# x and the output bias added in the feed-forward buffer during the last heads, an adding gather, one VectorE addition per output tile, eight banks

**Profile.** One profiled execution on the slowest core, in us unless ns is written; L12 is line 12 of the kernel. 1 busy time (PEld: TensorE's weight loads), 2 busy tenths in 40 slices (PEclk: granted clock), 3 DMA queues, 4 the chain that ended last, 5 costly groups with the idle time before them and its releaser, 6 DMA issues. The chain is left out here.

```text
span 1551.4 us, 39552 instructions
## 1 busy us (share of the span) xinstructions
PE 1452.7 (94%) x13111; PEld 472.1 (30%) x13111; DVE 1254.9 (81%) x2719; ACT 1270.4 (82%) x1574; POOL 359.3 (23%) x457
## 2 busy tenths in 40 slices
PE   6997999999999899989999899989998999999997
PEld 3553222222222222222222222222222222233225
DVE  5777899798888788878888788878887888888607
ACT  4653179899999899989999799979998999999980
POOL 5986036100110031100110031001100211000707
PEclk9998589899999999999999999989999999999998
DMA  6544201311322122211322132223211123110416
GB/s 219 177 131 153 53 2 38 77 46 46 66 66 49 45 55 55 61 29 52 66 62 50 44 66 66 49 51 65 62 47 33 44 61 62 35 38 17 115 27 208
DMA packets 83528, 104.17 MB, mean 67 GB/s; under 512 B 31301, under 2 KB 65749, under 8 KB 82530
## 3 DMA queue, kind: packets, MB, share of 16 engines
q1 hardware_dynamic: 67104, 66.89, 16.8%
q0 software_dynamic: 10512, 29.44, 7.6%
q10 hardware_dynamic: 5682, 4.95, 1.2%
HBM read 71.93 MB, written 24.42 MB: 62 GB/s over the span
## 5 line engine op out<-in xcount | busy, mean ns | idle before, releaser
L1179 ACT ACTIVATE probs<-st_ps 128x1024 f32<-128x1024 f32 x1024 | 1018.4, 1038 | 29.6 <-PE st_ps L1403 13.4
L1206 DVE TENSOR_REDUCE chunk_max<-wide_ps 128x1 f32<-128x512 f32 x1276 | 847.6, 686 | 182.3 <-PE wide_ps L1389 171.9
L1418 PE MATMUL o_ps<-probs,vh 128*32 128x256 f32 x8192 | 664.7, 397 | 34.8 <-issue 18.2
L1403 PE MATMUL st_ps<-q_st,k_st 51*128 51x512 f16 x2048 | 643.4, 388 | 0.0
L1389 PE MATMUL wide_ps<-k_st,q_st 48*128 48x512 f16 x1276 | 468.3, 396 | 8.2 <-DVE chunk_max L1206 2.3
L1145 ACT ACTIVATE apart_abs<-wide_ps 128x512 f32<-128x512 f32 x384 | 232.7, 606 | 132.8 <-PE wide_ps L1389 108.4
L1389 PE MATMUL wide_ps<-f_st,q_st 48*128 48x512 f16 x768 | 304.7, 398 | 8.8 <-DVE chunk_max L1206 7.0
L1418 PEld LDWEIGHTS o_ps<-probs,vh 128*32 128x32 f32 x8192 | 162.3, 108 | 393.2 <-issue 331.4
L1212 DVE CUSTOM_DVE_ANT_0 fold_sum<-wide_ps,apart_abs 128x512 bf16<-128x512 f32 x384 | 261.6, 681 | 5.5 <-PE wide_ps L1389 3.2
L1389 PEld LDWEIGHTS wide_ps<-k_st,q_st 48*128 48x128 f16 x1276 | 115.6, 93 | 323.5 <-issue 201.3
L1087 POOL COPY vh<-v_sb 128x256 f32<-128x256 f32 x32 | 12.5, 396 | 807.7 <-ACT o_acc L1165 804.4
(11 more groups left out here) (141 smaller groups left out, 762.5 us busy)
## 6 DMA issues: line engine op xcount, KB each, us to landing
q_st<-qk_parts SPq DMA_DIRECT2D x192, 64.0 KB, 2.6
k_st<-qk_parts SPq DMA_DIRECT2D x192, 64.0 KB, 2.6
qk_parts<-parts SPq DMA_DIRECT2D x16, 512.0 KB, 3.0
ffn_sorted<-y_tile SPq DMA_DIRECT2D x40, 128.0 KB, 2.0
xn<-xn_sb SPq DMA_DIRECT2D x8, 512.0 KB, 4.0
o_t<-o_acc SPq DMA_DIRECT2D x128, 32.0 KB
rden_t<-rden SPq DMA_DIRECT2D x32, 128.0 KB, 2.6
out_dram<-y_sb SPq DMA_DIRECT2D x32, 128.0 KB, 2.7
```

The costliest lines, as they stand in the source:

```text
L1179: nc.scalar.activation(probs[kt % P_BUFS][:, half * (L // 2):(half + 1) * (L // 2)], st_ps[half][:], ACT.Exp, scale=scale).then_inc(exp_do ...
L1206: nc.vector.tensor_reduce(maxima[:, qt, j:j + 1], wide_ps[k % WIDE][:], AX_X, ALU.max).then_inc(wide_read, 1)
L1403: mm = nc.tensor.matmul(st_ps[half][:, c * 512:(c + 1) * 512].rearrange("p (c q) -> p c q", c=2), k_st[u][HALF:HALF + RA, kt * P:(kt + 1) ...
L1418: last = nc.tensor.matmul(o_ps[VW * c:VW * (c + 1), half * OQ:(half + 1) * OQ], vh[u][:, kt, :], probs[kt % P_BUFS][:, q:q + OQ], start=(k ...
```

**Starting point.**

| what | value |
|---|---|
| median of 3 runs | 1547.37 us (1546.26 to 1548.03) |
| profiled execution: its own time, its span | 1553.24 us, 1551.4 us |
| PE (TensorE matmul) busy | 1452.7 us, 94% of the span |
| ACT (ScalarE) busy | 1270.4 us, 82% |
| DVE (VectorE) busy | 1254.9 us, 81% |
| POOL (GpSimd) busy | 359.3 us, 23% |
| read from HBM, written | 71.93 MB, 24.42 MB |
| start of the output stage's first matmul | 1509.03 us |

**Reference program.**

```python
# x: (2, 2048, 256) float32; 16 heads of 16 dimensions; 8 experts of 256 x 256
xn = layernorm(x)
qkv = xn @ w_qkv + b_qkv                       # q, k with rotary embedding
w = softmax(einsum('bhqd,bhkd->bhqk', q, k / sqrt(16)))
o = einsum('bhqk,bhkd->bhqd', w, v)            # (2, 16, 2048, 16) -> (2, 2048, 256)
attn = o @ w_out + b_out
idx = argmax(xn @ sign(tile_sigs).T, axis=-1)  # one expert per token
ffn = (xn @ W[idx]) + b[idx]
out = x + attn + ffn
```

**Modification.** x is loaded into ffn_sb (the v_sb buffer) in four parts during slot 29, GpSimd adds the output bias to each part there, and the gather of the feed-forward rows adds to what stands in the buffer instead of overwriting it. Stage c has no loads of x, no GpSimd additions and one VectorE addition per tile. It has eight PSUM banks (four before) and eight output tiles (eight before). The last normalisation signals each quarter of the sequence by itself, the last head's denominators are moved by ScalarE's queue, and the last reciprocal is taken ahead of tile 3 (tile 6 before).

```diff
@@ -185,12 +185,18 @@
     nc.vector.reciprocal(rden[a][:], den[a][:]).then_inc(rden_done, 1)
 
 
-def move_o(sp, slot, o_acc, o_t, den, o_moved):
+def move_o(sp, slot, o_acc, o_t, o_moved):
 
     a, first, g = slot % 2, slot % GROUP_HEADS * DH, slot // GROUP_HEADS
     for c in range(QC):
         sp.dma_start(o_t[first:first + DH, g, c * 512:(c + 1) * 512], o_acc[a][VW * c:VW * c + DH, :]).then_inc(o_moved[a], 16)
-        sp.dma_start(den[a][VW * c:VW * (c + 1), :],
+
+
+def move_den(engine, slot, o_acc, den, o_moved):
+
+    a = slot % 2
+    for c in range(QC):
+        engine.dma_start(den[a][VW * c:VW * (c + 1), :],
                      o_acc[a][VW * c + DH:VW * c + DH + 1, :].rearrange("a (p n) -> a p n", p=VW)).then_inc(o_moved[a], 16)
 
 
@@ -205,7 +211,7 @@
         sp.wait_ge(rden_in, 16 * slot)
     if slot >= GROUP_HEADS:
 
-        sp.wait_ge(normed, slot // GROUP_HEADS)
+        sp.wait_ge(normed, slot // GROUP_HEADS * QC)
     sp.dma_start(rden_t[first:first + DH, :], rden_dram[slot].partition_broadcast(DH)).then_inc(rden_in, 16)
 
 
@@ -215,9 +221,8 @@
     for a in range(2):
         pool.wait_ge(o_moved[a], 16 * MOVES * GROUP_HEADS // 2 * (g + 1))
     for c in range(QC):
-        last = nc.gpsimd.tensor_tensor(o_t[:, g, c * 512:(c + 1) * 512], o_t[:, g, c * 512:(c + 1) * 512],
-                                       rden_t[:, c * 512:(c + 1) * 512], ALU.mult)
-    last.then_inc(normed, 1)
+        nc.gpsimd.tensor_tensor(o_t[:, g, c * 512:(c + 1) * 512], o_t[:, g, c * 512:(c + 1) * 512],
+                                rden_t[:, c * 512:(c + 1) * 512], ALU.mult).then_inc(normed, 1)
 
 
 def stage_a(nc, x, w_qkv, b_qkv, w_out, b_out, sigs_t, bqk_cols, rope, ident, swap, rank, dispatch, token_id,
...
                 o_moved, rden_done, rden_out, rden_in, normed, rden_dram, onehot, ident_sb, ident_h,
             dispatch_sb, id_sb, q_st, k_st, f_st, stack_in, vh, shift, ones, before, chunk_max, exp_scale):
     SHIFT = SHIFTS * KT
+    X_AT = SLOTS - 3
+    X_PARTS = 4
+    XT = TILES // X_PARTS
+    x_tiles = x.rearrange("b (t p) d -> p (b t) d", p=P)
...
@@ -1065,9 +1076,14 @@
                 for c in ffn_tiles(slot - 1, i, u):
                     store_ffn(i - 1, c)
                 sp.wait_ge(o_read, slot)
-                move_o(sp, slot - 1, o_acc, o_t, den, o_moved)
+                move_o(sp, slot - 1, o_acc, o_t, o_moved)
+                move_den(sp, slot - 1, o_acc, den, o_moved)
                 if slot + HEAD_BUFS - 1 < SLOTS:
                     load_slot(slot + HEAD_BUFS - 1)
+                if slot == X_AT:
+                    sp.wait_ge(vh_done, SLOTS)
+                    for g in range(X_PARTS):
+                        sp.dma_start(ffn_sb[:, g * XT:(g + 1) * XT, :], x_tiles[:, g * XT:(g + 1) * XT, :]).then_inc(x_back[g], 16)
                 spread_rden(sp, slot - 1, rden, rden_t, rden_dram, rden_done, rden_out, rden_in, normed)
                 if slot + 1 < SLOTS:
                     load_shift(slot + 1, (slot + 1) % HEAD_BUFS)
@@ -1120,12 +1136,16 @@
                 if done and done % GROUP_HEADS == 0:
                     normalise(pool, nc, done // GROUP_HEADS - 1, o_t, rden_t, o_moved, rden_in, normed)
 
-            pool.wait_ge(vh_done, SLOTS)
+            for g in range(X_PARTS):
+                own = ffn_sb[:, g * XT:(g + 1) * XT, :]
+                pool.wait_ge(x_back[g], 16)
+                nc.gpsimd.tensor_tensor(own, own, bout_row[:].unsqueeze(1).broadcast_to([P, XT, D]), ALU.add).then_inc(biased_x, 1)
             for c in range(2):
                 pool.wait_ge(y_stored[c], 16 * (1 + NT // 2))
+            pool.wait_ge(biased_x, X_PARTS)
             for n in range(TILES):
-                nc.gpsimd.indirect_dma_start(ffn_sb[:, n, :], None, y_dram,
-                                             bass.IndirectOffsetOnAxis(row_of[:, n:n + 1], 0)).then_inc(back_in, 16)
+                nc.gpsimd.indirect_dma_start(ffn_sb[:, n, :], None, y_dram, bass.IndirectOffsetOnAxis(row_of[:, n:n + 1], 0),
+                                             compute_op=ALU.add).then_inc(back_in, 16)
             pool.wait_ge(back_in, 16 * TILES)
 
...
@@ -1517,74 +1537,50 @@
             values(SLOTS - 1, HEAD_BUFS - 1, KT - 1, 1)
 
 
-def stage_c(nc, x, out, o_t, rden_t, o_acc, den, rden, o_moved, rden_done, rden_out, rden_in, normed, rden_dram,
-            ffn_sb, wout_sb, bout_row):
-    BUFS = 4
+def stage_c(nc, out, o_t, rden_t, o_acc, den, rden, o_moved, rden_done, rden_out, rden_in, normed, rden_dram, rest_sb, wout_sb):
+    BUFS = 8
     with ExitStack() as ctx:
-        def sb(name, shape, dt=F32):
-            return ctx.enter_context(nc.sbuf_tensor(name, shape, dt))
-
         def sem(name):
             return ctx.enter_context(nc.semaphore(name))
 
-        x_sb = [sb(f"xc_sb{i}", [P, D]) for i in range(2 * BUFS)]
-        part_sum = [sb(f"part_sum{i}", [P, D]) for i in range(BUFS)]
-        y_sb = [sb(f"y_sb{i}", [P, D]) for i in range(2 * BUFS)]
+        y_sb = [ctx.enter_context(nc.sbuf_tensor(f"y_sb{i}", [P, D], F32)) for i in range(BUFS)]
         y_ps = [ctx.enter_context(nc.psum_tensor(f"y_ps{i}", [P, 512], F32)) for i in range(BUFS)]
-        x_in = [sem(f"xc_in{i}") for i in range(2 * BUFS)]
-        y_out = [sem(f"y_out{i}") for i in range(2 * BUFS)]
+        y_out = [sem(f"y_out{i}") for i in range(BUFS)]
         y_mm = sem("y_mm")
-        sum_done = sem("sum_done")
-        xb_done = sem("xb_done")
         y_done = sem("y_done")
-        x_rows = x.rearrange("b (t p) d -> (b t) p d", p=P)
         out_rows = out.rearrange("b (t p) d -> (b t) p d", p=P)
 
-        TURN = 2 * BUFS
         LAST = SLOTS - 1
+        GROUPS_DONE = (SLOTS // GROUP_HEADS - 1) * QC
         block = ctx.enter_context(nc.Block())
 
         @block.sync
         def _(sp):
-            def load(n):
-                sp.dma_start(x_sb[n % TURN][:], x_rows[n]).then_inc(x_in[n % TURN], 16)
-
-            def store(n):
-
-                sp.wait_ge(y_done, n + 1)
-                sp.dma_start(out_rows[n], y_sb[n % TURN][:]).then_inc(y_out[n % TURN], 16)
-
-            move_o(sp, LAST, o_acc, o_t, den, o_moved)
+            move_o(sp, LAST, o_acc, o_t, o_moved)
             spread_rden(sp, LAST, rden, rden_t, rden_dram, rden_done, rden_out, rden_in, normed)
             for n in range(TILES):
-                store(n)
-                if n + TURN < TILES:
-                    load(n + TURN)
-            for c in range(TURN):
-                sp.wait_ge(y_out[c], 16 * TILES // TURN)
+                sp.wait_ge(y_done, n + 1)
+                sp.dma_start(out_rows[n], y_sb[n % BUFS][:]).then_inc(y_out[n % BUFS], 16)
+            for c in range(BUFS):
+                sp.wait_ge(y_out[c], 16 * TILES // BUFS)
 
         @block.scalar
         def _(act):
-            for n in range(TURN):
-                act.dma_start(x_sb[n][:], x_rows[n]).then_inc(x_in[n], 16)
+            move_den(act, LAST, o_acc, den, o_moved)
 
         @block.gpsimd
         def _(pool):
-            for n in range(TILES):
-                if n == TURN:
-                    normalise(pool, nc, LAST // GROUP_HEADS, o_t, rden_t, o_moved, rden_in, normed)
-                pool.wait_ge(x_in[n % TURN], 16 * (n // TURN + 1))
-                nc.gpsimd.tensor_tensor(x_sb[n % TURN][:], x_sb[n % TURN][:], bout_row[:], ALU.add).then_inc(xb_done, 1)
+            normalise(pool, nc, LAST // GROUP_HEADS, o_t, rden_t, o_moved, rden_in, normed)
 
         @block.tensor
         def _(pe):
             for n in range(TILES):
                 b, t = divmod(n, KT)
-                if n == KT:
-                    pe.wait_ge(normed, SLOTS // GROUP_HEADS)
+                if b and t % (KT // QC) == 0:
+                    pe.wait_ge(normed, GROUPS_DONE + t // (KT // QC) + 1)
                 if n >= BUFS:
 
-                    pe.wait_ge(sum_done, n - BUFS + 1)
+                    pe.wait_ge(y_done, n - BUFS + 1)
                 for k in range(KD):
                     last = nc.tensor.matmul(y_ps[n % BUFS][:, 0:D], o_t[:, b * KD + k, t * P:(t + 1) * P], wout_sb[:, k, :],
                                             start=(k == 0), stop=(k == KD - 1))
@@ -1592,29 +1588,14 @@
 
         @block.vector
         def _(dve):
-            def add_ffn(n):
+            for n in range(TILES):
+                if n == 3:
+                    take_rden(dve, nc, LAST, LAST % HEAD_BUFS, den, rden, o_moved, rden_done, rden_out)
                 dve.wait_ge(y_mm, n + 1)
                 if n >= BUFS:
 
-                    dve.wait_ge(y_done, n - BUFS + 1)
-                nc.vector.tensor_tensor(part_sum[n % BUFS][:], y_ps[n % BUFS][:, 0:D], ffn_sb[:, n, :],
-                                        ALU.add).then_inc(sum_done, 1)
-
-            def add_x(n):
-                dve.wait_ge(sum_done, n + 1)
-                dve.wait_ge(xb_done, n + 1)
-                if n >= TURN:
-
-                    dve.wait_ge(y_out[n % TURN], 16 * (n // TURN))
```

(21 more changed lines are left out.)

**Effect.** The kernel needs nearly the same time, 0.38% less.

The changed kernel took 1540.51 us (median of 20 runs, 1533.95 to 1547.29), the kernel before 1546.32 us (median of 20 runs, 1540.84 to 1551.23). The ratio is 0.9962, with a 95% interval of 0.9948 to 0.9975: faster by 5.8 us, somewhat over half of the 10.9 us forecast.

The account below looks back on a forecast made before the run. TensorE bounds the heads, so the gain lies in the output stage: 1509.0 us plus 28.2 us of tiles plus about 3 us ends at 1540.2 us, 11.2 us less than 1551.4 us; expected 1536.5 us, range 1532.5 to 1542.5 us.

Parts of the forecast that it names:

- TensorE would run through 32 tiles at 0.88 us: Output stage: TensorE runs without pause, 28.2 us from 1509.0 to 1537.2 us; last addition and store add about 3 us.
- one reason, GpSimd's additions and the normalisation between them: Old output stage: GpSimd adds bias, breaks off for normalisation (2.85 us wait, 4.92 us work), catches up over 8.98 us.
- stores having SyncE's queue to themselves: Output stage after the change: SyncE's queue carries only stores; no separate time given.
- for VectorE slowed by GpSimd while it searches: Attention heads: an allowance of 0.5 us for GpSimd's moved work slowing VectorE.
- 35 us of slack: Adding gather in the heads: still fits at half pace, with 35 us to spare; old issues ended at 1473 us.
- bytes moving at half the pace: Adding gather in the heads: may move its bytes at half the pace, yet fit, as the DMA share was 0.40.
- the 2.7 us at which the prediction saw the gather hold the output stage back: Gather: over 2.7 us per tile instead of 1.2, ending after 1520 us; time about 1552 us; chance of slower 0.07.
- GpSimd's additions were put at 26 us: Bias additions moved into the heads: 32 tile sizes at 0.82 us each, 26 us.
- not 259: x loads moved into the heads: 4 MB from about 1403 us, some 16 us at 259 GB/s.
- an end near 1432 us: Heads: GpSimd's additions done near 1432 us, just when the gather could start before, at 1433.3 us.

Follow-up runs that it names:

- the kernel with both edits: Kernel before, with the output bias left out and the 24 later x loads issued by ScalarE's queue: 1538.14 us, ratio 0.9955.

**Why the prediction was right about the end and wrong about the heads.**

**The main cause of the measured 5.8 us.** The forecast was 1536.5 us, 10.9 us less than before; measured were 1540.51 us and 5.8 us less. Behind the 5.8 us stand two effects of opposite sign. The output stage, freed of x and the bias, fell from 42.4 to 30.6 us. The bias additions that were moved into the heads collided with one small VectorE operation and gave back 3.4 us in slot 29 of the trace, and about 5 us by the medians: the changed kernel stands at 0.9962 of the kernel before (0.9948 to 0.9975), with the bias left out it stood at 0.9927 (0.9903 to 0.9951), and with only the last quarter of the additions held behind that operation, the output whole, at 0.9929 (0.9908 to 0.9951). The trace's 3.4 us lies inside what these intervals allow; whether the loss is larger than that in most executions was not measured. The two stretches together make 8.5 us, some 2.7 us more than the medians, and that difference stays open.

**The output stage: right in its sum.** It was forecast that TensorE would run through 32 tiles at 0.88 us with about 3 us behind, 31.2 us in all and 11.2 us less. It ran through in 27.9 us, with 2.6 us behind, 30.6 us in all and 11.9 us less, at the full clock; the pause of 6.5 us and the reduced clock after it were gone.

**Why it was long before: only half right.** The prediction named one reason, GpSimd's additions and the normalisation between them; it did count on stores having SyncE's queue to themselves, but priced nothing for it. With these additions alone left out, the old output stage still took 39.9 us, since SyncE's queue issued a store and a load of x each 1.0 us. With the loads alone put on ScalarE's queue it took 41.8 us, since GpSimd's order was still there. With both it took 36.2 us: the first store, issued 10.4 us into the stage, held back VectorE and through four full banks TensorE (2.58 us), and the last normalisation ended 18.6 us into the stage, just as TensorE had caught up. The change removed all of these, which is why the sum held though the reason was incomplete; that much was luck, since the one reason named was worth 2.5 us by itself; what each part of the change beyond the first two gave was not measured.

**The heads: the step that failed.** The prediction allowed 0.5 us "for VectorE slowed by GpSimd while it searches". The searches themselves were not slowed. What was hit was one operation, a tensor_scalar, of 128x16 elements, float32 to float16, both in SBUF, which makes the shift of the next head: 2.58 us instead of 0.17 us. It waited until GpSimd's four additions, one run from 1402.03 to 1420.10 us, were over; the last of them was under way when it began. VectorE began nothing else before 1420.05 us, so the PSUM banks of the search stayed full, TensorE stood still for 2.53 us, and its granted clock then fell to 0.50 for a stretch of 2 us, between 0.78 and 0.87. A term of 0.5 us was 3.4 us. With the bias left out slot 29 took 40.55 us, as before the change, instead of 43.93 us, and so it did with all the additions made and only the last quarter held until VectorE had finished the shift. The Trainium skill, "SBUF — State Buffer", section "Who interferes with whom", has VectorE and GpSimd share a pair of ports as an exclusive lock: a tensor_scalar can take it in its two-port modes, an instruction with two SBUF inputs contends with a GpSimd instruction that reads SBUF, and a tensor_reduce never contends; "Whoever issues first gets the shared pair for the whole instruction". The trace agrees in which operations are hit: the tensor_scalar was stretched, a tensor_reduce of SBUF just ahead of it took its usual 0.20 us and one of PSUM its 0.68 us. In the old output stage, with GpSimd's additions out and the loads of x on ScalarE's queue, additions with two SBUF inputs took 1.15 us beside GpSimd's multiplications and 0.41 us without them. These got in once per GpSimd instruction, about 1.4 us apart, as the quoted sentence has it. The tensor_scalar did not: with the bias added in 32 instructions of 0.76 us instead of four of 4.6 us, it took 6.57 us and ended at 1422.34 us, with the end of the run (1422.31 us) and not with that of an instruction. Why the two kinds differ no run shows, nor in which mode the tensor_scalar ran.

**The gather: harmless, with less to spare than said.** The prediction gave 35 us of slack, reckoned from the old issues' end at 1473 us, and held that the adding gather would still fit, even with its bytes moving at half the pace. It fitted, but each issue took 1.55 us instead of 0.95 us, with the bias left out too, so that the last ended at 1488.4 us. The term that was mis-sized is the issue, not the bytes. A tile took 1.86 us, far from the 2.7 us at which the prediction saw the gather hold the output stage back. With the four additions, and so the gather, put behind VectorE's operation, the output stage could open only 7.5 us after the gather's last issue had ended, 3.5 us late, and was itself 3.1 us longer, its first tiles at half the clock. By that run's 7.5 us, the changed kernel's slack is an estimated 1505.4 - 1488.4 - 7.5 = 9.5 us.

**The additions and loads moved: over-sized.** GpSimd's additions were put at 26 us, from tile-sized ones that ran beside VectorE's; four large ones took 18.1 us, and x came at up to 380 GB/s, not 259. So they ended 29.6 us into slot 29, at 1420 us of that trace, and not the 34.5 us into it that an end near 1432 us in the trace before would be. VectorE's operation begins 27.0 us into the slot in both traces, so the run as it was forecast would have met it too: no reckoning was made of what VectorE does at that moment.

**What to carry to other kernels.**

When work is moved onto an idle GpSimd beside a busy VectorE, list VectorE's operations that may have to wait for GpSimd (here a tensor_scalar within SBUF and additions with two SBUF inputs) and place GpSimd's run between them: one of 0.17 us, met by a run of 18 us, gave back 3.4 of the 11.9 us that a whole stage's rework had won. Cutting GpSimd's work into small instructions did not help that tensor_scalar, as they followed each other without a wait; a wait on VectorE's own semaphore did, as long as what came behind still ended in time. And when a stage is longer than its main engine's work, count each engine and each queue over the stage before naming one as the reason.

**What the runs showed of the hardware that was not expected.**

- A VectorE tensor_scalar within SBUF that meets GpSimd's additions waited for the end of their unbroken run: 6.41 us longer with 32 of 0.76 us, past some ten of them, and ended 0.03 us after the last. With four of 4.6 us it met the last one, was 2.41 us longer and ended 0.04 us after it. Each was seen once.
- VectorE additions with two SBUF inputs did get in between GpSimd's multiplications of 128x512 (1511.0 to 1516.5 us in the kernel with both edits): 1.15 us each instead of 0.41 us, and GpSimd's took up to 1.45 us instead of 1.26 us.
- Other operations were not stretched beside the additions: a reciprocal in SBUF (0.25 us at 1416.13 us, as before), reductions, and additions with one input in PSUM and one in SBUF (0.42 us at 1412.92 us).
- A gather that adds costs GpSimd 1.55 us an issue instead of 0.95 us, 32 x 0.6 = 19 us over the whole, with the same rows of 1 KB.
